# Second attention: GpSimd's inverse roots and query splits ordered by a semaphore at every step

## The diff under test

Every dependent step of the root (`root`, `newton`) now raises the semaphore `pool_stepped`, and GpSimd waits for its count, in place of `drain()`. In the second attention the query split inside the loop is `split_stepwise` in place of `split`. The count is kept by `after_step` for all of these. `root` and `newton` serve the first attention too; its splits keep their drains.

```diff
+        def after_step(pool, ins):
+            pool_steps[0] += 1
+            ins.then_inc(pool_stepped, 1)
+            pool.wait_ge(pool_stepped, pool_steps[0])
+
         def split_stepwise(pool, f, w):
...
-            pool.tensor_copy(pt[:, 0], whole).then_inc(pool_stepped, 1)
-            pool.wait_ge(pool_stepped, step - 2)
...
+            after_step(pool, pool.tensor_copy(pt[:, 0], whole))
+            after_step(pool, pool.tensor_tensor(r, whole, pt[:, 0], ALU.subtract))
+            after_step(pool, pool.tensor_copy(pt[:, 1], r))
             pool.tensor_tensor(pt[:, 2], r, pt[:, 1], ALU.subtract).then_inc(parts_ready[w], 1)
...
-            eng.tensor_tensor(a, of(mean_var[:, :, 0], at), y, ALU.mult)
-            eng.drain()
-            return eng.tensor_scalar(off, a, -1.0, None, ALU.mult)
+            after_step(pool, pool.tensor_tensor(a, of(mean_var[:, :, 0], at), y, ALU.mult))
+            return pool.tensor_scalar(off, a, -1.0, None, ALU.mult)
...
-            eng.tensor_scalar(nh, var, LN_EPS, None, ALU.add)
-            eng.drain()
-            eng.tensor_copy(b, nh.bitcast(I32))
-            eng.tensor_scalar(nh, nh, -0.5, None, ALU.mult)
-            eng.drain()
-            eng.tensor_scalar(y.bitcast(I32), b, -0.5, float(MAGIC), ALU.mult, ALU.add)
+            after_step(pool, pool.tensor_scalar(nh, var, LN_EPS, None, ALU.add))
+            pool.tensor_copy(b, nh.bitcast(I32))
+            after_step(pool, pool.tensor_scalar(nh, nh, -0.5, None, ALU.mult))
+            after_step(pool, pool.tensor_scalar(y.bitcast(I32), b, -0.5, float(MAGIC), ALU.mult, ALU.add))
             for _ in range(3):
-                eng.drain()
-                eng.tensor_tensor(a, y, y, ALU.mult)
...
+                after_step(pool, pool.tensor_tensor(a, y, y, ALU.mult))
+                after_step(pool, pool.tensor_tensor(a, a, nh, ALU.mult))
+                after_step(pool, pool.tensor_scalar(a, a, 1.5, None, ALU.add))
+                after_step(pool, pool.tensor_tensor(y, y, a, ALU.mult))
-            eng.drain()
...
                 if fed(n):
-                    split(pool, f, 0)
+                    if kept:
+                        split_stepwise(pool, f, 0)
+                    else:
+                        split(pool, f, 0)
```

More of the change, by code:

```diff
@@ L194, in sem @@
             return signal(f"{name}_{layer}")
-        pool_stepped, pool_splits = sem("pool_stepped"), [0]
+        pool_stepped, pool_steps = sem("pool_stepped"), [0]
         measured = sem("measured")
@@ L375, in split_stepwise @@
             whole, r, pt = full[:, j, at], rest[:, at], parts[:, j, at]
-            step = 3 * (pool_splits[0] + 1)
-            pool_splits[0] += 1
             pool.wait_ge(taken[w], f + 1)
@@ L407, in stats_at, with root @@
             return NT + ring[0] * TPB + t if ring else f * TPB + t
-        def root(eng, f, n):
+        def root(pool, f, n):
             def of(ap, lo=f * TPB):
@@ L415, in root, with newton @@
             y, off, a = of(rstd), of(offset), of(near)
-            newton(eng, y, of(mean_var[:, :, 1], at), of(spread), of(bits), a)
-            eng.tensor_tensor(a, of(mean_var[:, :, 0], at), y, ALU.mult)
-            eng.drain()
-            return eng.tensor_scalar(off, a, -1.0, None, ALU.mult)
-        def newton(eng, y, var, nh, b, a):
-            eng.tensor_scalar(nh, var, LN_EPS, None, ALU.add)
-            eng.drain()
-            eng.tensor_copy(b, nh.bitcast(I32))
-            eng.tensor_scalar(nh, nh, -0.5, None, ALU.mult)
-            eng.drain()
-            eng.tensor_scalar(y.bitcast(I32), b, -0.5, float(MAGIC), ALU.mult, ALU.add)
-            for _ in range(3):
-                eng.drain()
-                eng.tensor_tensor(a, y, y, ALU.mult)
-                eng.drain()
[L433 to L438, removed]
+            newton(pool, y, of(mean_var[:, :, 1], at), of(spread), of(bits), a)
+            after_step(pool, pool.tensor_tensor(a, of(mean_var[:, :, 0], at), y, ALU.mult))
+            return pool.tensor_scalar(off, a, -1.0, None, ALU.mult)
+        def newton(pool, y, var, nh, b, a):
+            after_step(pool, pool.tensor_scalar(nh, var, LN_EPS, None, ALU.add))
+            pool.tensor_copy(b, nh.bitcast(I32))
+            after_step(pool, pool.tensor_scalar(nh, nh, -0.5, None, ALU.mult))
+            after_step(pool, pool.tensor_scalar(y.bitcast(I32), b, -0.5, float(MAGIC), ALU.mult, ALU.add))
+            for _ in range(3):
+                after_step(pool, pool.tensor_tensor(a, y, y, ALU.mult))
+                after_step(pool, pool.tensor_tensor(a, a, nh, ALU.mult))
+                after_step(pool, pool.tensor_scalar(a, a, 1.5, None, ALU.add))
+                after_step(pool, pool.tensor_tensor(y, y, a, ALU.mult))
         @block.sync
```

## The computation

```python
def _layernorm(x, axis=-1, eps=1e-05):
    m = jnp.mean(x, axis=axis, keepdims=True)
    v = jnp.var(x, axis=axis, keepdims=True)
    return (x - m) / jnp.sqrt(v + eps)

x = x + _L0_xattn_ref(_layernorm(x), ctx, ctx, mask, Wq, Wk, Wv, Wout, b_out, 1)
x = x + _L0_ffn_ref(_layernorm(x), ...)                 # 16 experts, top 2
x = x + _L1_xattn_ref(_layernorm(x), ctx, ctx, Wq, bq, Wk, bk, Wv, bv, Wo, bo)
x = x + _L1_ffn_ref(_layernorm(x), ...)                 # 7 experts and a shared one

def _L1_xattn_ref(query, key, value, ...):              # 16 heads of 16 elements
    Q, K, V = proj(query, Wq, bq), proj(key, Wk, bk), proj(value, Wv, bv)
    weights = softmax(einsum('bhqd,bhkd->bhqk', Q, K) / sqrt(16))
    return einsum('bhqk,bhkd->bhqd', weights, V) reshaped @ Wo + bo
```

## The kernel as it stood

| what | value |
| --- | --- |
| time, median of 3 runs | 1250.6 us (1248.63 to 1253.42) |
| the profiled execution's own time | 1245.86 us |
| its span in the profile | 1244.2 us |
| TensorE busy over the span | 1110.4 us (89%) |
| VectorE busy | 719.1 us (58%) |
| ScalarE busy | 596.1 us (48%) |
| GpSimd busy | 369.5 us (30%) |

### Its profile

How to read it: one execution, slowest core, us unless ns; L and a number is a source line. 1 busy time by engine, 2 the same in 40 slices (tenths; PEclk the granted TensorE clock), 3 DMA queues, 4 the chain that set the end, 5 groups by cost and what they waited for, 6 DMA issues and landing times. The chain is left out here.

```text
span 1244.2 us, 26112 instructions
## 1 busy us (share of the span) xinstructions
PE 1110.4 (89%) x8283; PEld 958.7 (77%) x8284; DVE 719.1 (58%) x1974; ACT 596.1 (48%) x1211; POOL 369.5 (30%) x508
## 2 busy tenths in 40 slices
PE   5899998889999975887786599999999999999997
PEld 3677775479999963554454389999999999999996
DVE  4877786652222246777775755555555555555556
ACT  3576675333323333766675344444444444444432
POOL 6467641024543126455411055000000000000252
PEclk9899999999999995998899789999999999999999
DMA  7775570867777837544660232123223232232132
GB/s 179 170 189 130 139 202 9 320 254 242 222 234 216 246 109 162 96 83 80 102 99 1 101 106 79 56 64 113 77 87 112 63 113 79 86 111 63 50 98 81
DMA packets 84620, 156.33 MB, mean 126 GB/s; under 512 B 11251, under 2 KB 55341, under 8 KB 83776
## 3 DMA queue, kind: packets, MB, share of 16 engines
q1 hardware_dynamic: 67520, 117.54, 35.3%
q0 software_dynamic: 10256, 31.68, 8.9%
q10 hardware_dynamic: 6768, 6.16, 1.5%
HBM read 116.86 MB, written 39.20 MB: 125 GB/s over the span
## 5 line engine op out<-in xcount | busy, mean ns | idle before, releaser
L2288 PE MATMUL e_ps<-xT_e,wp_e 128*128 128x384 f32 (+1 forms) x1344 | 245.2, 331 | 4.0 <-DVE wp_e L2162 4.0
L2288 PEld LDWEIGHTS e_ps<-xT_e,wp_e 128*128 128x128 f32 x1344 | 221.6, 188 | 5.4 <-issue 4.1
L2120 ACT ACTIVATE act_a_e<-e_ps 128x256 f32<-128x256 f32 (+2 forms) x176 | 77.8, 442 | 160.7 <-PE e_ps L2288 153.9
L2218 DVE TENSOR_TENSOR hid_e<-act_a_e,e_ps 128x256 f32<-128x256 f32 (+2 forms) x176 | 87.0, 494 | 115.8 <-ACT act_a_e L2120 98.2
L946 ACT ACTIVATE probs<-att_ps 128x384 f32<-128x384 f32 (+1 forms) x256 | 130.0, 544 | 34.7 <-PE att_ps L1070 24.8
L2124 ACT ACTIVATE hidp_e<-hid_e 128x256 fp32r<-128x256 f32 (+2 forms) x176 | 83.8, 476 | 125.9 <-DVE hid_e L2218 119.0
L2220 DVE TENSOR_TENSOR hidp_e<-hid_e,hidp_e 128x256 fp32r<-128x256 f32 (+2 forms) x176 | 87.8, 499 | 95.4 <-ACT hidp_e L2124 89.6
L2305 PE MATMUL e_ps<-wp_e,hidp_e 128*128 128x256 f32 (+1 forms) x1008 | 138.4, 282 | 2.9 <-DVE xres L2178 1.2
L2305 PEld LDWEIGHTS e_ps<-wp_e,hidp_e 128*128 128x128 f32 (+1 forms) x1008 | 130.6, 184 | 4.9 <-issue 4.1
L2071 POOL DMA_DIRECT2D done<-y_e x7 | 6.2, 890 | 384.8 <-DVE y_e L2202 384.8
L1743 ACT ACTIVATE hid_e<-e_ps,b_ahead 128x128 f32<-128x128 f32 x188 | 53.6, 368 | 122.7 <-PE e_ps L1848 122.7
(11 more groups left out here) (253 smaller groups left out, 1869.3 us busy)
## 6 DMA issues: line engine op xcount, KB each, us to landing
w_e<-in_W SPq DMA_DIRECT2D x47, 512.0 KB
w_e<-in_W SPq DMA_DIRECT2D x57, 384.0 KB, 3.1
ks<-parts SPq DMA_DIRECT2D x96, 128.0 KB, 4.3
qs<-parts SPq DMA_DIRECT2D x96, 128.0 KB, 5.9
parts<-cut SPq DMA_DIRECT2D x24, 384.0 KB, 2.9
w_ahead<-in_W SPq DMA_DIRECT2D x4, 2048.0 KB, 16.8
x_e<-rows SPq DMA_DIRECT2D x8, 768.0 KB, 5.6
done<-y_e ACTq DMA_DIRECT2D x47, 128.0 KB
```

Of the source, the lines that this page charges most:

```text
L2120: act.activation(act_a[:, u % 2, 0:n], ps[:, AB + u % 2, 0:n], ACT.Silu).then_inc(silu_ready, 1)
L2218: dve.tensor_tensor(hid[:, u % 2, 0:n], act_a[:, u % 2, 0:n], ps[:, BB + u % 2, 0:n], ALU.mult).then_inc(mixed, 1)
L2288: last = pe.matmul(ps[:, bank + u % 2, 0:n], weights(lot, c, pw)[:, (b * DC + d) * P:(b * DC + d + 1) * P], xT[:, px, d, t0:t0 + n], start ...
```

## Expected

The prediction took TensorE, VectorE and ScalarE passing scores to set the second attention's batches, with GpSimd's savings mostly slack. About 2 us from the queries plus 2 us more gave 1250.6 - 4 = 1246.6 us, 8 times in 10 between 1239.5 and 1253.

## Timing with the edit

The kernel now needs 0.62% less time.

The kernel after takes 1241.62 us in the median of 20 runs, the kernel before 1250.95 us in the median of 20. The ratio is 0.9938 with a 95% interval of 0.9925 to 0.9950: faster by 0.62%, which is 7.8 us with an interval of 6.3 to 9.4. One of the 20 runs after (1286.92 us) fell in a slower state of the chip, and the ratio leaves it out. The two medians lie 9.3 us apart, at the upper end of that interval.

A forecast was written before the change was run, and what follows sets the result against it.

The forecast's parts named there:

- the stall: Second attention: the root's first drain after a batch's second gather holds GpSimd, about 4 us a batch in four batches.
- the stated range: Whole kernel: 8 times in 10 between 1239.5 and 1253 us, around the predicted 1246.6 us.
- The cheaper handovers: GpSimd, second attention: near 0.07 us saved for each of some 17 handovers, 1 us a batch, little on the path.
- The late stack of queries: Queries split late in batch 1: TensorE's 1.5 us wait goes, with what follows from it, about 2 us.
- GpSimd out of VectorE's way, and the clock: VectorE's row-combining group: splits and gathers leave it; with fewer stops TensorE's clock may rise; 2 us more.
- TensorE's clock: 568 to 590 us: clock may be granted above 0.85, against 1.00 later on; part of the second 2 us.
- The way to a loss: Earlier splits and gathers stretch VectorE's maxima in other groups, some 1 us in each of five batches; about 1253.5 us.

## Looking back

### Why the prediction was right, and where a term was too small

The prediction was faster by 4 us, 1246.6 us; measured were 1241.6 us, 7.8 us faster by the ratio and 9.3 between the medians. The direction, the stall and the stated range held; one term was too small. The outcome that I held likeliest did not come: "within 0.5%" had a chance of 0.62, "over 0.5%", which was measured (0.62%, interval 0.50 to 0.75), one of 0.3.

**The stall and its end.** The step said that the first drain behind a gather holds GpSimd for some 4 us a batch and that a semaphore would not. It held. In the split that already stepped by a semaphore, the second step had started at 487.91 us and the gather landed at 489.76. The four holds before were 1.78, 4.46, 5.30 and 4.16 us, and after the change each next step starts within 0.3 us of the step before it. The three longer ones ended 0.29 us after the gather's rows had landed: the drain waited for the landing. With a single drain put back behind each root's first step, holds of 1.78 to 6.25 us returned and the kernel took 1246.7 us, so about half of the gain went with one handover of 19 a batch.

**The cheaper handovers.** I put them at 0.07 us each, about 1 us a batch. In batch 4, which has no gather, the root took 6.07 us before (604.43 to 610.50) and 5.03 us after (602.61 to 607.64): 1.04 us, as said, and off the path by itself.

**The late stack of queries: about 2 us.** Near in size. The group in which TensorE waited for the queries took 7.65 us before and 5.93 after: 1.72 us; in a second profile of the kernel before it took 7.06 us, which makes 1.13. It is read from these traces and not isolated: with the stores of the queries held back the kernel took 1245.5 us, but TensorE showed no such wait.

**GpSimd out of VectorE's way, and the clock: 2 us.** This term failed in size. Its first half, GpSimd's operations beside VectorE's, is the main cause of the gain. Batches 1 to 4 took 103.33 us before and 95.50 after. Of these 7.83 us, 3.94 us are VectorE's small operations no longer stretched by GpSimd's: "stretch" is what they took beyond 0.17 us (steps on the row maxima) and 0.47 us (combines of gathered rows), in all 6.44 us before and 2.50 after. 1.72 us are the queries. What is left, 2.2 us, lies in the second groups of batches 2 and 4, where TensorE's clock was higher; with the stretch that is 6.1 us against the 2 predicted. Against the second profile of the kernel before (104.27 us) the same sum is 8.77 us: 6.07 of stretch, 1.13 of queries and 1.6 left. So the stretch is the larger part either way.

The reason for the error: I priced the collisions as leftovers, without adding up the durations beyond 0.17 and 0.47 us in the rows of VectorE. The sum was there to be had, since in the first group each stretched operation lengthens the group by as much. The runs show it: with no drain, but the splits held back to where they had been, the kernel took 1246.8 us and batches 1 to 4 took 102.2 us against 95.5; with nothing held back and three more GpSimd operations in each first group, 1245.0 us and 99.9 us. In eight profiles, of the kernel before (twice), of the kernel after and of five variants of it, the first group's length less the stretch was the same within 0.4 us in each batch, within 0.2 us in three of the four.

The Trainium skill, "SBUF — State Buffer", section "SBUF: two separate sides", gives a mechanism that fits in part: GpSimd and VectorE share one pair of ports, as a lock for a whole instruction, which an operation of VectorE needs when it has two inputs in SBUF (against a GpSimd operation that reads SBUF) or runs in a mode that uses two ports; the one that comes second waits. The trace agrees in that a step of 1.60 us, 0.17 when free, ended 0.04 us after GpSimd's, and that the reductions, which read PSUM, stayed at 0.67 to 0.69 us. The order does not come out of the rows: the step had begun 0.29 us before that GpSimd operation, while GpSimd issued a gather. Which mode a step ran in, no run here shows.

**TensorE's clock.** The prediction hoped for a higher granted clock between 568 and 590 us; it was 0.85 before and 0.84 after. It rose elsewhere. View by stretches (window, length, busy us of PE, PEld, DVE, ACT and POOL, granted clock, DMA share, GB/s), kernel before, second group of batches 2, 3 and 4:

```profile
542.64:549.08 6.44, 6.43 (x48) 4.67 (x52) 4.21 (x11) 4.66 (x9) 2.83 (x5) 0.74 1.06 183
568.91:577.82 8.91, 7.46 (x48) 4.86 (x52) 5.56 (x10) 4.76 (x8) 4.72 (x6) 0.68 1.05 174
...
596.62:603.95 7.33, 7.26 (x48) 4.76 (x52) 4.11 (x10) 4.68 (x8) 0.00 (x0) 0.63 1.08 132
```

The same groups of the kernel after:

```profile
547.42:552.55 5.13, 5.05 (x48) 3.44 (x52) 4.11 (x11) 4.34 (x9) 2.76 (x3) 1.00 1.05 151
570.41:577.89 7.48, 7.45 (x48) 4.87 (x52) 4.12 (x10) 4.77 (x8) 1.70 (x2) 0.62 0.84 127
595.69:602.14 6.45, 6.38 (x48) 4.62 (x52) 4.21 (x11) 4.65 (x8) 0.00 (x0) 0.74 0.79 98
```

The group is bound by TensorE (in batch 3 before, a stretched step of VectorE adds 1.43 us), and its 48 matrix products take 5.05 us at a clock of 1.00 and 6.38 to 7.46 us where part of it ran at 1.2 in place of 2.4 GHz. Before each of these groups lies a first group in which TensorE is busy for 4.3 to 4.5 us of 6.3 to 8.1 us. Why the clock stayed up in batch 2 after the change and not in batch 3 is open, and so is how much of the clock's 2.2 us belongs to the change: in the second profile of the kernel before, the second group of batch 4 took 6.57 us at 0.71, close to the 6.45 after, and that of batch 2 took 6.54.

**The way to a loss.** It said that GpSimd, earlier, would stretch VectorE's row maxima in other groups by some 1 us a batch. After the change batches 1 to 4 have no such stretch outside their first groups. A little of it did move, into the last group of batch 0, which took 4.94 us in place of 4.58. VectorE, then GpSimd, kernel after:

```profile
515.95 0.60 DVE L693 TENSOR_SCALAR top_parts<-row_tops 128x8 bf16<-128x8 f32 x1
...
515.37 1.15 POOL L388 TENSOR_TENSOR cut<-rest,cut 128x512 bf16<-128x512 f32 x1
```

The step of 0.60 us took 0.21 before the change. In the third group of batch 5 the two steps are stretched by 1.15 us in place of 0.78. Together that is under 1 us of the five that this way needed: most collisions were removed and not moved.

**What stays open.** The stretch of batches 1 to 4 shows 7.83 us, as much as the ratio (7.8 us); the medians say 9.3. Single profiles differ by several us ahead of that stretch, so whether there is a rest is not told. How much belongs to the clock, and what the hold of 1.78 us in batch 0 waits for, stay open too.

### What to carry to other kernels

Between dependent steps of one engine, a semaphore waits for the step; a drain can also wait for what was issued earlier and is none of the steps' business, here until a gather had landed. Look for the first drain behind an indirect DMA, not for the number of drains. And an engine off the path can cost by where it runs: add up how much longer the critical engine's small operations take than their shortest, and see whose operation ends with them. Here that sum was 6.44 us in four batches before the change, and the change took away 3.94 of it.

### What the runs showed of the hardware

- A drain of GpSimd behind an indirect DMA let the next step start 0.29 us after the gather's rows had landed, in nine holds of nine in batches 1 to 3; that was 6.4 to 9.0 us after the gather's issue had ended. A wait on a semaphore raised by the step itself let it start 0.3 us after that step's start, in batches 1 and 2 after the change before the gather had landed (553.31 against 555.85 us).
- Between two steps of GpSimd's root, a drain left 0.15 us idle, a semaphore 0.08 us.
- VectorE's step on 128 x 8 elements took 0.17 us alone and up to 1.67 us beside a GpSimd operation, and its combining of 128 x 256 elements 0.47 and up to 2.52 us; the reductions that read PSUM took 0.67 to 0.69 us in batches 1 to 4 of all eight profiles.
